# Plain attention: the shift made behind the last maxima, projections around it, its wait split by head groups

### What is the reference?

```python
EMBED, HEADS, HEAD_DIM = 128, 16, 8
qkv = jnp.einsum('bsd,ed->bse', input_tensor, qkv_weight) + qkv_bias
q, k, v = jnp.split(qkv, 3, axis=-1)
q, k, v = (to_heads(q), to_heads(k), to_heads(v))
scores = jnp.einsum('bhqd,bhkd->bhqk', q, k) / jnp.sqrt(jnp.float32(HEAD_DIM))
probs = jax.nn.softmax(scores, axis=-1)
attn = jnp.einsum('bhqk,bhkd->bhqd', probs, v)
out = jnp.einsum('bsd,ed->bse', attn, out_weight) + out_bias
```

### What was edited?

The order of the plain attention gets new numbers. The making of the shift on VectorE (`shift_made`) and its transposing on TensorE (`shift`) get places of their own, as do VectorE's copy of it (`keep_shift`) and ScalarE's (`keep_rest`). TensorE waits for VectorE's two groups ahead of head 0 and for ScalarE's two ahead of head 8, where it waited for both ahead of head 0. The causal attention keeps its order.

```diff
 PLAIN_AT = dict(
     step=57,
-    center=1,
-    norm=7,
-    low=9,
-    project=[10, 12, 15, 21],
-    v=18,
-    shift=76,
-    keep_shift=77,
-    spread_k=[13, 2],
-    scores=[25, 30, 33, 35, 38, 40, 43, 45, 49, 52, 55, 58, 61, 64, 67, 70],
-    shifted=[79, 82, 85, 88, 89, 92, 95, 100, 101, 104, 107, 108, 111, 114, 119, 123],
-    values=[94, 100, 104, 110, 114, 119, 128, 131],
-    end=[135, 141, 146, 153, 159, 165],
-    split=[38, 55])
+    center=0,
+    norm=15,
+    low=17,
+    project=[21, 23, 25, 30],
+    v=24,
+    shift_made=76,
+    shift=79,
+    keep_shift=80,
+    keep_rest=83,
+    spread_k=[24, 2],
+    scores=[31, 36, 39, 41, 44, 46, 49, 51, 55, 58, 61, 64, 67, 70, 73, 75],
+    shifted=[85, 88, 91, 94, 95, 98, 101, 106, 107, 110, 113, 114, 117, 120, 125, 128],
+    values=[100, 106, 110, 116, 120, 125, 133, 134],
+    end=[141, 147, 152, 158, 163, 169],
+    split=[44, 61])
...
-                for name in ("center", "norm", "low", "v", "shift", "keep_shift"):
+                for name in ("center", "norm", "low", "v", "shift_made", "shift", "keep_shift", "keep_rest"):
                     if at == AT[name]:
                         pieces[name](b, p)
...
-                def keep_shift(b, p):
+                def keep_rest(b, p):
                     if not causal:
 
                         act.wait_ge(shift_set, 2 * b + 1)
...
-                def shift_(b, p):
+                def shift_made(b, p):
 
                     dve.wait_ge(max_done, HEADS * (b + 1))
...
                     if h == 0 and causal:
                         pe.wait_ge(shift_in, 16 * b + 16)
                     elif h == 0:
+                        pe.wait_ge(shift_set, 2 * b + 1)
+                    elif h == HEADS // 2 and not causal:
                         pe.wait_ge(shift_set, 2 * b + 2)
```

More of the change, by code:

```diff
@@ L84 @@
     v=15,
+    shift_made=74,
     shift=74,
     keep_shift=75,
+    keep_rest=75,
     scores=[24, 27, 30, 33, 36, 39, 42, 45, 48, 51, 54, 57, 60, 63, 66, 69],
@@ L334, in _ @@
                                   scores=nothing, split=nothing, shifted=nothing, values=nothing, end=nothing,
-                                  shift=nothing, keep_shift=keep_shift), sp.Fori)
+                                  shift_made=nothing, shift=nothing, keep_shift=keep_shift, keep_rest=nothing), sp.Fori)
             @block.gpsimd
@@ L379, in _ @@
                               scores=nothing, split=split, shifted=shifted, values=nothing, end=nothing,
-                              shift=nothing, keep_shift=nothing), pool.Fori)
+                              shift_made=nothing, shift=nothing, keep_shift=nothing, keep_rest=nothing), pool.Fori)
                 if later is not None:
@@ L451, in _ @@
                               scores=nothing, split=split, shifted=shifted, values=values, end=end,
-                              shift=nothing, keep_shift=keep_shift), act.Fori)
+                              shift_made=nothing, shift=nothing, keep_shift=nothing, keep_rest=keep_rest), act.Fori)
             @block.vector
@@ L567, in _ @@
                               scores=scores, split=nothing, shifted=nothing, values=nothing, end=end,
-                              shift=shift_, keep_shift=keep_shift), dve.Fori)
+                              shift_made=shift_made, shift=nothing, keep_shift=keep_shift, keep_rest=nothing), dve.Fori)
             @block.tensor
@@ L705, in _ @@
                               scores=scores, split=nothing, shifted=shifted, values=values, end=end,
-                              shift=shift_, keep_shift=nothing), pe.Fori)
+                              shift_made=nothing, shift=shift_, keep_shift=nothing, keep_rest=nothing), pe.Fori)
 class CausalWeights:
```

### What did one profiled run look like?

How to read it: one execution, slowest core, us unless ns; L and a number is a source line. 1 busy time by engine, 2 the same in 40 slices (tenths; PEclk the granted TensorE clock), 3 DMA queues, 4 the chain that set the end, 5 groups by cost and what they waited for, 6 DMA issues and landing times. The chain is left out here.

```text
span 841.8 us, 16858 instructions
## 1 busy us (share of the span) xinstructions
PE 694.1 (82%) x5072; PEld 563.9 (67%) x5073; DVE 508.1 (60%) x1383; ACT 369.2 (44%) x841; POOL 341.1 (41%) x492
## 2 busy tenths in 40 slices
PE   1888888898774999998089999999998526999991
PEld 1666666665474888887078887888785425888880
DVE  3757777778267455554675767676671383555554
ACT  5266666676541333332325545555454212333332
POOL 1545455446123666663002222222223025666640
PEclk9779999999955899999578999999999657999996
DMA  8500000000020111121300000000000201111115
GB/s 306 202 0 2 2 0 0 0 0 1 1 60 6 42 46 44 44 44 29 100 1 2 4 2 2 0 1 1 1 0 3 59 1 35 45 45 44 44 35 157
DMA packets 24192, 29.59 MB, mean 35 GB/s; under 512 B 4177, under 2 KB 20178, under 8 KB 23634
## 3 DMA queue, kind: packets, MB, share of 16 engines
q1 hardware_dynamic: 19026, 18.51, 6.8%
q0 software_dynamic: 5120, 10.50, 4.9%
HBM read 20.47 MB, written 8.39 MB: 34 GB/s over the span
## 5 line engine op out<-in xcount | busy, mean ns | idle before, releaser
L375 POOL TENSOR_SCALAR_AFFINE_SELECT cw_probs<-cw_probs 128x256 f32<-128x256 f32 x128 | 52.2, 410 | 154.5 <-ACT cw_probs L417 154.0
L1305 POOL DMA_INDIRECT y_dram<-m_ys,m_dst_row x80 | 78.8, 985 | 69.3 <-DVE m_ys L1255 69.3
L1216 ACT COPY m_hid_t<-m_ps 128x256 f32<-128x256 f32 x80 | 29.8, 373 | 155.9 <-PE m_ps L1175 155.9
L853 POOL DMA_INDIRECT m_xs<-xn_dram,m_src_row x80 | 77.5, 969 | 45.5 <-issue 20.7
L520 DVE TENSOR_REDUCE a_row_max<-a_ps_s 128x2 f32<-128x512 f32 x128 | 85.0, 685 | 16.4 <-PE a_ps_s L627 14.8
L1183 PEld LDWEIGHTS m_ps<-down_w,m_hid_t 128*128 128x128 f32 x640 | 82.8, 191 | 11.0 <-issue 4.8
L1183 PE MATMUL m_ps<-down_w,m_hid_t 128*128 x640 | 85.2, 276 | 1.3 <-DVE m_hid_t L1247 1.3
L417 ACT ACTIVATE cw_probs<-c_ps_st 128x512 f32<-128x512 f32 (+1 forms) x128 | 62.7, 493 | 52.3 <-PE c_ps_st L578 49.2
L357 POOL TENSOR_TENSOR a_k_st<-a_k_all,consts 96x256 fp32r<-96x256 f32 x128 | 73.8, 612 | 29.1 <-DVE a_k_all L508 29.1
L421 ACT ACTIVATE a_probs<-a_ps_st 128x512 f32<-128x512 f32 x128 | 73.2, 597 | 18.6 <-PE a_ps_st L661 17.1
L1247 DVE COPY m_hid_t<-m_ps 128x256 f32<-128x256 f32 x80 | 34.0, 425 | 56.9 <-PE m_ps L1175 56.9
(11 more groups left out here) (235 smaller groups left out, 1847.5 us busy)
## 6 DMA issues: line engine op xcount, KB each, us to landing
m_y<-y_dram SPq DMA_DIRECT2D x16, 256.0 KB, 4.9
gate_lo<-in_gate_w SPq DMA_DIRECT2D x1, 2048.0 KB, 10.0
up_lo<-in_up_w SPq DMA_DIRECT2D x1, 2048.0 KB, 15.0
down_w<-in_down_w SPq DMA_DIRECT2D x1, 2048.0 KB, 19.5
xn_dram<-m_xn SPq DMA_DIRECT2D x8, 256.0 KB, 2.4
m_xs<-xn_dram,m_src_row POOLq DMA_INDIRECT x80, 2.6
y_dram<-m_ys,m_dst_row POOLq DMA_INDIRECT x80, 2.3
cw_probs<-in_c_wqT SPq DMA_DIRECT2D x1, 1024.0 KB
```

The lines of the kernel that those rows point to most:

```text
L375: pool.affine_select(out=diag, in_=diag, compare_op=ALU.is_ge, fill=0.0, base=0, pattern=[[0, 2], [1, P]], channel_multiplier=-1).then_inc ...
L853: pool.indirect_dma_start(out=xs[t % RING][:, :], out_offset=None, in_=xn_dram[:, :], in_offset=bass.IndirectOffsetOnAxis(ap=src_row[:, t: ...
L1305: pool.indirect_dma_start(out=y_dram[:, :], out_offset=bass.IndirectOffsetOnAxis(ap=dst_row[:, t - 2:t - 1], axis=0), in_=ys[(t - 2) % RIN ...
```

### How long did it take before?

| what | value |
|---|---|
| time, median of 3 runs (lowest to highest) | 844.27 us (843.21 to 844.87) |
| time of the profiled execution | 843.55 us |
| its span in the profile | 841.8 us |
| TensorE busy | 694.1 us, 82% of the span |
| VectorE busy | 508.1 us, 60% |
| ScalarE busy | 369.2 us, 44% |
| GpSimd busy | 341.1 us, 41% |

### What was predicted before the run?

It took TensorE as setting the pace, busy 20.69 us of a 23.60 us steady step; 2.06 - 0.3 - 1.4 - 0.2 plus some 0.3 gave about 0.5 us a step, 3.5 us in seven: 840.8 us, between 835 and 846.

### What happened to the run time?

The kernel needs nearly the same time, 0.31% less.

| kernel | median us (lowest to highest) | runs | ratio to the kernel before, 95% interval |
|---|---|---|---|
| before, same chips | 843.90 (841.60 to 844.89) | 12 | |
| after | 840.73 (838.20 to 844.72) | 12 | 0.9969 (0.9956 to 0.9982) |

The change makes the kernel faster by 0.31%, 3.2 us by the medians. The profiled execution after took 839.7 us with a span of 837.9 us.

A forecast was written before the change was run, and what follows sets the result against it.

The forecast's parts named there:

- its sum: Plain attention's steps: 2.06 - 0.3 - 1.4 - 0.2 plus some 0.3, about 0.5 us a step, 3.5 us in seven steps.
- the wait for the low half of x: TensorE's first projection in a steady step waits 0.44 us for the low half of x; this wait was expected to go.
- the one for ScalarE's copy: Shifted scores wait 0.35 us for ScalarE's half of the shift rows; its copy was expected out of head 0's way.
- the one for the shift: TensorE's transposes of the shift wait 1.27 us for VectorE; this was expected to shrink to 0.3 us.
- VectorE's queue: Transposes opening the old batch's end wait for VectorE's values' bias, last of four pieces; 1.4 us a step given back.
- The late maxima: VectorE begins the next maxima about a microsecond later in a step; counted as 0.2 us given back.
- smaller gaps filled: Other, smaller gaps of TensorE in a step get filled; some 0.3 us a step gained.
- seven steps: About seven plain-attention steps carry both a new batch and an old one; 3.5 us gained in all.

### Why was the prediction right, and where its sum was not?

The main cause is that the shift is made right behind the last maxima and transposed between projections, so that a steady step loses three waits of TensorE, 0.44, 1.27 and 0.35 us, and gets one of 1.36 us for them. At full clock that takes the step from 23.6 to 22.97 us. With the making of the shift alone put back behind the first projection's low half the kernel took 850.53 us, more than before the change. But TensorE's clock falls behind the new wait in some steps, and that takes 3.8 us back: with TensorE kept busy through the wait the kernel took 836.93 us instead of 840.73. In the profiled execution, 3.9 us shorter than the one before, this used up the whole gain of the steady steps; what was gained there lies in the first and the last batches, 4.2 us.

- What goes. The prediction said that the wait for the low half of x and the one for ScalarE's copy go and the one for the shift shrinks to 0.3 us. In the steady step all three went; VectorE's shift took 0.18 us and was ready before the first projection ended. With the split of the wait alone undone the kernel took 840.67 us, so that part did not carry the gain: ScalarE's copy ends behind another wait.
- What comes. It said that VectorE's queue (low half, copy, low half, bias) holds up the transposes of the end for 1.4 us. They waited 1.35 to 1.36 us, six times, for 8.1 us in all. With the bias alone moved ahead of the copy on VectorE the wait was gone and the kernel took 832.70 us.
- The late maxima. It counted 0.2 us; the scores waited 0.16 to 0.17 us for a row maximum in the steady step.
- Two smaller terms cancelled. It kept 0.3 us for the shift's wait, which measured nothing, and counted 0.3 us of smaller gaps filled. The waits above make 2.06 - 1.36 - 0.16 = 0.54 us of the 0.6 us that a step at full clock gained, so that hardly 0.1 us is left for such gaps.
- The step of the prediction that failed is its sum, "about 0.5 us a step, 3.5 us in seven steps". At full clock the step gained 0.6 us, but the sum priced the new wait of 1.36 us by its length alone. Behind it TensorE's clock fell in three of the five steady steps of the profiled execution, and these took 23.98 to 24.22 us, longer than before the change. With TensorE kept busy by unused transposes through that wait, every steady step took 22.9 us and the kernel 836.93 us: the clock gave back 3.8 us. Five steps of 0.5 us were to give 2.5 us; in the profiled execution the five steady steps lost 0.3 us.
- What made up for it lay almost outside the sum: in the profiled executions the first and the last batches together gained 4.2 us, where the sum had two steps of 0.5 us. In the first batch before, TensorE waited 2.10 us for the shift; after, the shift's transposes there did not wait. The waits for row maxima of the first 66 us did not shrink (2.0 us in total before, 2.5 us after), and one of 1.1 us for GpSimd's copies of k came up. Over the first and last batches TensorE was idle for 1.5 us less and busy for 2.7 us less with nearly the same matmuls. Its clock is at the lower level in a part of them (granted clock 0.50 from 30 to 42 us in both), so the clock may have more of the 4.2 us than the waits; no run separates the two. The figure also differs between runs: with TensorE kept busy through the wait these batches took 3.9 us less than before, with the split of the wait undone 6.2 us less.

So it is luck that the 840.8 us forecast lie so close to the 840.73 us measured: in the profiled executions the steady steps missed their share of the 3.5 us forecast by 2.8 us, and the batches around them gave 3.2 us more than theirs. The waits that go and the one that comes were seen; the clock behind the new wait, and the gain at both ends of the stage, were not.

### What carries over to other kernels?

When a reordering trades several waits of TensorE for one, price that one twice: by its length, and by the clock of the work behind it. Here the second price, 3.8 us, was more than the whole gain that was measured. Before moving matmuls, look at the queue of the engine that releases them: here a 0.49 us piece put two places earlier on VectorE was worth 8 us on top, more than twice the measured gain of 3.2 us. And where a median agrees with a forecast, cut both traces at the same event and compare stretch by stretch before believing the reason.

### What did the runs show of the hardware?

TensorE's clock fell behind a wait of 1.36 us, and not each time. In the kernel after, TensorE stood for 0.37 us, worked for a projection and stood for 1.36 us, 0.95 us busy in 2.33 us; in three of five steps the clock then was at its lower level of 1.2 GHz for 3.4 us (granted clock 0.52 in that stretch, matmuls 0.21 us apart instead of 0.12), at a cost of 1.0 to 1.25 us a step. In the other two the same sequence left it at 2.4 GHz; why, no run shows. In the kernel before, with 1.27 us for the shift and waits of 0.44 us apart from it, no steady step of the profiled execution lost it. Only one execution of each kernel was traced, so how many steps lose it in the others is not shown. Their mean granted clocks hint that it differs: of the 12 runs after, that of 844.72 us has 0.885 and that of 838.20 us 0.896. But of the 14 runs of the kernel before, that of 845.47 us has 0.903 and that of 841.21 us 0.895, so the clock is not all that spreads the times.

The Trainium skill's page "TensorE: Matmul & The Clock Gate", section "What's actually happening", says that the throttled state is the default and that activity releases it. The runs agree on both: the first projection of the kernel before, with TensorE idle for all but 0.7 us up to 18.37 us, has its matmuls 0.21 us apart, and ten transposes whose output nobody reads, 1.25 us of work per step, kept the clock at 1.00 in all five steady steps and made the kernel 0.45% faster.
